# Attention stage: score columns taken out of the mixing product, scores formed on GpSimd, composition steps moved

## Chip, cores and metric

The kernel runs on one core of one Trainium2 chip. The metric is device time in microseconds (us): the median of several runs, with one further execution profiled.

## What is computed

Two transformer layers in one kernel. The change lies in the second layer's attention, and in the projection ahead of it:

```python
xn = _ln(x, g1, b1)                                   # b=4, n=1024, 256 wide, H=16 heads of 16
q = _lin(xn, Wq, bq).reshape(b, n, H, HD) / np.sqrt(HD)
k = _lin(xn, Wk, bk).reshape(b, n, H, HD)
score = softmax(einsum('bihd,bjhd->bhij', q, k), axis=-1)
v = _lin(xn, Wv, bv).reshape(b, n, R, HD)             # R=8 value rows
out = einsum('bhij,bjrd->bihrd', score, v)
qv = _lin(xn, Wqv, bqv).reshape(b, n, H, 1, QK) / np.sqrt(QK)
comp = concatenate([broadcast(qv), out], axis=-1) @ Ws.T + bs
comp = softmax(comp, axis=3)                          # over the 8 rows
out = (comp * out).sum(axis=3).reshape(b, n, DIM)
```

So for each batch, head and query, 8 rows of 16 mixed values are formed, each row gets a score (its dot product with the 16 entries of `Ws` that belong to `out`, plus a part from `qv`), and the rows are summed with the softmax of these 8 scores.

## The kernel before

Stages follow each other with a barrier between them: first layer, experts, `stage_project` (line 1265), `stage_attention` (line 1608), `stage_tail`. All matmul data of the attention sits in SBUF; the queues of the engines (TensorE, DVE = VectorE, ScalarE, GpSimd = POOL, SyncE = SP) each run their own instructions in order and wait on semaphores.

**The projection** makes for each token a row `values` of width `V_WIDTH` = 154: 128 values (8 rows x 16), 8 score columns (`V_SCORE`), a column of ones (`V_ONE`), a column of nothing, and 16 query columns (`V_QUERY`). The score columns exist because `fold` (line 1318) multiplies `Wv` and `bv` by `Ws` beforehand: three multiplies (line 1324) and three reductions (line 1330) on DVE. With them the mixing product delivers the scores of the mixed rows along with the rows, because the dot product with `Ws` is linear.

**The attention** works on 64 heads (4 batches x 16). One head has 8 query tiles of 128; a step of the pipeline (`steps`, line 1683) has 8 slots and handles several heads at once: the maxima of head u, the scores and their exponential of head u-1, the mixing of head u-2, the composition of head u-3. Six steps or so at the ends are written out, the 56 heads between them run in a loop (`Fori`) whose semaphore counts depend on the trip.

In a slot t TensorE issues, in this order: a pair of products for the maxima (`max_tile`, line 1797, working two tiles ahead), a pair for the scores (line 1807), and the mixing of query tile t (line 1832): 8 f32 products, `prob` as weights (128x128), `values[:, ..., 0:V_USED]` with `V_USED` = 137 columns streaming. In slot 6 (`SPREAD_SLOT`) a transpose (line 1846) of the split maxima stands between scores and mixing, and the maxima product comes last; in slot 7 the maxima product stands in the middle of the mixing, after 4 of 8 products.

DVE reads the maxima of each slot out of PSUM (`read_max`, line 1899, two reductions). After slot 1's reads (`COMPOSE_SLOT` = 1) comes `composition`: reciprocal of the sums (1929), scores times reciprocal (1933), plus the query part (1936), row maximum (1940), subtract (1942). ScalarE takes the exponential in slot 2 (1879). After slot 3's reads comes `composition_weights` (1948 to 1954). After slot 5's reads comes `split_max` (1904 to 1914), which the transpose waits for, and ahead of slot 6's reads `spread_max` (1918), which the next maxima product waits for.

GpSimd waits for the weights and forms the weighted sum of the 8 rows: a multiply of 128x1024 (1763), adds of 512 and 256 (1770) and the last one of 128 into `attended` (1774). ScalarE copies the mixed rows out of PSUM in three groups (1867), the last one at the end of the step; the first group's copy waits until the composition of the head two before is done.

Of the kernel before, what the change touches and what calls it, by code (L numbers as in the profile page):

```python
# [1255 lines left out]


V_ALL = ROWS_V * HEAD_DIM
V_SCORE, V_ONE, V_QUERY = V_ALL, V_ALL + ROWS_V, V_ALL + ROWS_V + 2
V_WIDTH = V_QUERY + HEADS  # L1260
V_USED = V_ONE + 1
SPLITS = 3
# [2 lines left out]
def stage_project(nc, x_in, h_d, parts_d, values_d, mod_d, w):  # L1265
# [6 lines left out]
    with ExitStack() as ctx:  # L1272
# [20 lines left out]
        wqv = sb("wqv", [P, KT, HEADS * QUERY_V])  # L1293
        bqv = sb("bqv", [P, HEADS * QUERY_V])
        ws = sb("ws", [P, QUERY_V + HEAD_DIM + 1])
        prod_v = sb("prod_v", [P, KT + 1, V_ALL])
        fold_in, fold_step, power_ready, folded = (
            room.sem("fold_in"), room.sem("fold_step"), room.sem("power_ready"), room.sem("folded"))

# [18 lines left out]
        def fold(vec):  # L1318
            step = Steps(vec, fold_step)
            step.n = 4  # L1320
            vec.wait_ge(fold_in, 16 * 6)

            for n, source in enumerate([raw[:, k, 0:V_ALL] for k in range(KT)] + [v_bias[:, 0:V_ALL]]):
                vec.tensor_tensor(prod_v[:, n].rearrange("p (r d) -> p r d", d=HEAD_DIM),
                                  source.rearrange("p (r d) -> p r d", d=HEAD_DIM),
                                  ws[:, QUERY_V:QUERY_V + HEAD_DIM].unsqueeze(1).to_broadcast([P, ROWS_V, HEAD_DIM]),
                                  ALU.mult).then_inc(fold_step, step.one())
            step.wait()
            for n, out in enumerate([raw[:, k, V_SCORE:V_ONE] for k in range(KT)] + [v_bias[:, V_SCORE:V_ONE]]):
                vec.tensor_reduce(out, prod_v[:, n].rearrange("p (r d) -> p r d", d=HEAD_DIM), X_AXIS,  # L1330
                                  ALU.add).then_inc(fold_step, step.one())

            query = [(wqv[:, k], raw[:, k, V_QUERY:]) for k in range(KT)] + [(bqv[:], v_bias[:, V_QUERY:])]
            for source, out in query:
                vec.tensor_tensor(source.rearrange("p (h n) -> p h n", n=QUERY_V),
                                  source.rearrange("p (h n) -> p h n", n=QUERY_V),
                                  ws[:, 0:QUERY_V].unsqueeze(1).to_broadcast([P, HEADS, QUERY_V]),
                                  ALU.mult).then_inc(fold_step, step.one())
            step.wait()
            for source, out in query:  # L1340
                vec.tensor_reduce(out, source.rearrange("p (h n) -> p h n", n=QUERY_V), X_AXIS,
                                  ALU.add).then_inc(fold_step, step.one())
            step.wait()
            for source, out in query:
                vec.tensor_scalar(out, out, float(QUERY_V) ** -0.5, None, ALU.mult).then_inc(fold_step, step.one())
            step.wait()
            vec.tensor_scalar(v_bias[:, V_QUERY:], v_bias[:, V_QUERY:], ws[:, QUERY_V + HEAD_DIM:], None,
                              ALU.add).then_inc(fold_step, step.one())
            vec.tensor_copy(w_v[0][:], raw[:]).then_inc(fold_step, step.one())
            step.wait()  # L1350
            vec.tensor_tensor(w_v[1][:], raw[:], w_v[0][:].bitcast(F32), ALU.subtract).then_inc(folded, 1)
# [253 lines left out]
                trips(vec, trip_of)  # L1605


def stage_attention(nc, parts_d, values_d, attended, tail):

# [13 lines left out]
    GROUPS = -(-TILES // GROUP)  # L1625
    AHEAD = 2
    SPREAD_SLOT = TILES - AHEAD
    COMPOSE_SLOT = 1
    with ExitStack() as ctx:
        room = Room(nc, ctx, "at")  # L1630
        sb, sem = room.sb, room.counter
# [9 lines left out]
        recip, weight = sb("recip", [P, TILES]), sb("weight", [P, TILES, ROWS_V])  # L1641
        row_max, row_sum = sb("row_max", [P, TILES]), sb("row_sum", [P, TILES])
        product = sb("product", [P, TILES, ROWS_V, HEAD_DIM])
        max_ps = [room.ps(f"max{n}", [P, 512]) for n in range(HALVES)]
        score_ps = [room.ps(f"score{n}", [P, SEQ]) for n in range(2)]
        out_ps = [room.ps(f"out{n}", [P, 512]) for n in range(2)]
        turned_ps = max_ps[0][:].bitcast(BF16)[:, 0:P]

        values_in = room.sem("values_in")
        constants, const_step = room.sem("constants"), room.sem("const_step")  # L1650
        q_in, k_in = [sem(f"q_in{n}") for n in range(SLOTS)], [sem(f"k_in{n}") for n in range(SLOTS)]
        max_full = [sem(f"max_full{n}") for n in range(HALVES)]
# [55 lines left out]
        with nc.Block() as block:  # L1708
            @block.sync
            def _(sp):  # L1710
                def load(head):
# [3 lines left out]
                    for n, (q_part, k_part) in enumerate(((0, 0), (1, 0), (2, 0), (0, 1), (1, 1), (0, 2))):  # L1715
                        for which, part, stack, landed in ((0, q_part, q_stack, q_in), (1, k_part, k_stack, k_in)):
                            sp.dma_start(stack[head.slot][n * HEAD_DIM:(n + 1) * HEAD_DIM, :],
                                         parts_d[which, b, part, bass.ds(h * HEAD_DIM, HEAD_DIM), :]
                                         ).then_inc(landed[head.slot], 16)

                load(Head(0, 0))
                load(Head(0, 1))
                sp.dma_start(values[:], values_d.rearrange("(t p) n -> p t n", p=P)).then_inc(values_in, 16)
# [14 lines left out]
            def _(pool):  # L1738
# [13 lines left out]
                pool.memset(product[:, 0, 0, 0:1], 0.0).then_inc(constants, 1)  # L1752
                ahead.gpsimd(pool)
                sums = Steps(pool, pool_step)

                def step_of(u, number):
                    head = stages(u, number)[3]
                    if head is None:
                        return
                    b, h = head.number // HEADS, head.number % HEADS  # L1760
                    pool.wait_ge(weight_ready, head.at(1, 1))
                    pool.wait_ge(composed, head.at(1, 0))
                    pool.tensor_tensor(product[:].rearrange("p t r d -> p t (r d)").rearrange("p t (r d) -> p t r d", d=HEAD_DIM),  # L1763
                                       mixed[head.half][:, :, 0:V_ALL].rearrange("p t (r d) -> p t r d", d=HEAD_DIM),
                                       weight[:].unsqueeze(3).to_broadcast([P, TILES, ROWS_V, HEAD_DIM]),
                                       ALU.mult).then_inc(pool_step, sums.one())
                    n = ROWS_V // 2
                    while n > 1:
                        sums.wait()
                        pool.tensor_tensor(product[:, :, 0:n], product[:, :, 0:n], product[:, :, n:2 * n],  # L1770
                                           ALU.add).then_inc(pool_step, sums.one())
                        n //= 2
                    sums.wait()
                    pool.tensor_tensor(attended[:, bass.ds(b * TILES, TILES), bass.ds(h * HEAD_DIM, HEAD_DIM)],
                                       product[:, :, 0], product[:, :, 1], ALU.add).then_inc(composed, 1)
                    sums.restart()
# [110 lines left out]
            def _(vec):  # L1887
# [3 lines left out]
                def step_of(u, number):  # L1891
# [31 lines left out]
                    def composition():  # L1923
# [6 lines left out]
                        step.wait()  # L1930
                        if number is None or head.offset > 0:
                            vec.wait_ge(composed, head.at(1, 0))
                        vec.tensor_tensor(weight[:], m[:, :, V_SCORE:V_ONE], column(recip[:], TILES, ROWS_V),
                                          ALU.mult).then_inc(vec_step, step.one())
                        step.wait()
                        vec.tensor_tensor(weight[:], weight[:],
# [20 lines left out]
                    for t in range(TILES):  # L1957
# [4 lines left out]
                            read_max(*work)  # L1962
                        if composing and t == COMPOSE_SLOT:
                            composition()
                        if composing and t == COMPOSE_SLOT + 2:
                            composition_weights()
                        if maxima and t == SPREAD_SLOT - 1:
                            split_max()
# [488 lines left out]
def network(nc, x, c_t, wmod0, wmod1, ga_hidden, ga_qk, ga_out, ga_ln_cols, ga_v_bias, ga_gate_bias, ga_b_out,  # L2457
# [25 lines left out]
    with nc.sbuf_tensor("attended", [P, BATCH * TILES, DIM], F32) as attended, ExitStack() as tail_ctx:  # L2483
        tail = TailWeights(nc, tail_ctx, mod_cols, dict(
            WfT=WfT, Wr1T=Wr1T, Wr2T=Wr2T, W_rT=W_rT, W_kT=W_kT, W_vT=W_vT, bf=bf, br2=br2, cols=tail_cols))
        stage_attention(nc, parts, values, attended, tail)
        clear_semaphores(nc)
        stage_tail(nc, attended, h, x_moe, out, mod, tail)

# [48 lines left out]
```

## Time and profile before

| | us |
|---|---|
| median of 3 runs | 3564.89 (3562.59 to 3565.04) |
| the profiled execution | 3565.09 |
| its span, first to last instruction | 3563.3 |
| TensorE busy (18240 products) | 3139.5 (88%) |
| TensorE weight loads | 2589.5 (73%) |
| DVE busy | 2303.4 (65%) |
| ScalarE busy | 1317.5 (37%) |
| GpSimd busy | 575.7 (16%) |

The first maxima product of the attention starts at 1743.4 us and the last weighted sum ends at 3198.4, so the stage is two fifths of the span. A product's record begins when it is issued and lasts over its whole latency; records of consecutive products overlap. What a product costs in a row of products is therefore the distance from start to start, not the duration in the record. Shares of busy time are means over stages with different limits.

### The profile page before, as it was taken

To read this page: it belongs to the slowest core of one execution; us is meant where nothing else is said; L and a number is where in the kernel's file an instruction comes from. 1 tells how busy PE (TensorE), PEld (TensorE's weight loads), DVE (VectorE), ACT (ScalarE), POOL (GpSimd) and SP (SyncE) were. 2 spreads that over 40 slices of the span, in tenths; PEclk is the share of its full clock that TensorE was granted. 3 is DMA by queue.
4 is the path that set the end of the run, shared out by engine and by line. 5 is a ranking of instruction groups with operands and counts; after the bars stand their busy time and mean duration, and the time that the engine had idled before them with its cause. 6 is when DMAs were issued, how large, how long until landed. Compare 5 with 4: busy or idle time off the path is not lost. (4 is left out here: it accounts for less than half of the span.)

```text
span 3563.3 us, 54815 instructions
## 1 busy us (share of the span) xinstructions
PE 3139.5 (88%) x18240; PEld 2589.5 (73%) x18240; DVE 2303.4 (65%) x4893; ACT 1317.5 (37%) x1835; POOL 575.7 (16%) x559
## 2 busy tenths in 40 slices
PE   4998957999999999935699999999999999986766
PEld 2776755788777877724388888888888888875665
DVE  4776647667666766578666666666666666636776
ACT  1444433223222322213344444444444444434443
POOL 0110110000000000033011111111111111123443
PEclk7999978999999999956699999999999999997888
DMA  3010024223222322133400000000000000001111
GB/s 113 19 36 18 24 85 133 86 72 99 84 87 74 95 86 80 63 106 130 140 16 18 18 18 18 18 18 18 18 18 18 18 18 18 15 13 51 50 50 38
DMA packets 144558, 186.71 MB, mean 52 GB/s; under 512 B 25252, under 2 KB 88356, under 8 KB 143916
## 3 DMA queue, kind: packets, MB, share of 16 engines
q1 hardware_dynamic: 143708, 184.68, 16.9%
q8 instruction: 69, 1.13, 0.1%
q10 hardware_dynamic: 720, 0.40, 0.1%
q14 instruction: 61, 0.50, 0.0%
HBM read 147.76 MB, written 33.03 MB: 51 GB/s over the span
## 5 line engine op out<-in xcount | busy, mean ns | idle before, releaser
L1832 PEld LDWEIGHTS at_out<-at_values,at_prob 128*128 128x128 f32 x8192 | 1034.1, 189 | 79.2 <-issue 0.6
L1832 PE MATMUL at_out<-at_values,at_prob 128*128 (+1 forms) x8192 | 1053.0, 280 | 0.0
L1899 DVE TENSOR_REDUCE at_half_max<-at_max 128x1 f32<-128x512 f32 x1024 | 659.0, 686 | 425.4 <-PE at_max L1797 419.6
L1874 ACT ACTIVATE at_prob<-at_score 128x1024 f32<-128x1024 f32 x512 | 523.7, 1023 | 746.3 <-PE at_score L1807 744.5
L1092 ACT ACTIVATE moe_hidden<-moe_hidden,moe_b 128x512 f32<-128x512 f32 x320 | 219.4, 688 | 655.0 <-PE moe_hidden L125 594.3
L1797 PE MATMUL at_max<-at_k_stack,at_q_stack 96*128 96x512 bf16 x1024 | 324.2, 386 | 26.3 <-DMA at_k_stack<-parts_dram 15.4
L1763 POOL TENSOR_TENSOR at_product<-at_mixed,at_weight 128x1024 f32<-128x1024 f32 x64 | 123.3, 1926 | 1141.7 <-DVE at_weight L1954 1141.7
L1807 PE MATMUL at_score<-at_q_stack,at_k_stack 120*128 120x512 bf16 x1024 | 306.7, 380 | 0.4 <-ACT at_prob L1874 0.4
L123 PE MATMUL moe_hidden<-moe_x_t_hi,moe_w_hi 128*128 128x512 f32 x640 | 256.5, 401 | 25.5 <-PEq L922 21.0
L1208 DVE TENSOR_TENSOR moe_hidden<-moe_hidden,moe_spread 128x512 f32<-128x512 f32 x256 | 176.7, 690 | 150.5 <-ACT moe_hidden L1092 147.5
L124 PE MATMUL moe_hidden<-moe_x_t_lo,moe_w_hi 128*128 128x512 f32 x640 | 255.2, 399 | 0.0
L125 PE MATMUL moe_hidden<-moe_x_t_hi,moe_w_lo 128*128 128x512 f32 x640 | 254.7, 398 | 0.0
L124 PE MATMUL moe_y<-moe_scaled_lo,moe_w_hi 128*128 128x512 f32 x640 | 253.7, 396 | 0.0
L123 PE MATMUL moe_y<-moe_scaled_hi,moe_w_hi 128*128 128x512 f32 x640 | 253.2, 396 | 0.0
L125 PE MATMUL moe_y<-moe_scaled_hi,moe_w_lo 128*128 128x512 f32 x640 | 253.0, 395 | 0.0
L1214 DVE TENSOR_TENSOR moe_scaled_lo<-moe_hidden,moe_scaled_hi 128x512 fp32r<-128x512 f32 x320 | 221.8, 693 | 11.0
L1212 DVE CAST moe_scaled_hi<-moe_hidden 128x512 fp32r<-128x512 f32 x320 | 137.0, 428 | 117.2 <-PE moe_y L125 105.2
L1807 PEld LDWEIGHTS at_score<-at_q_stack,at_k_stack 120*128 120x128 bf16 x1024 | 98.6, 97 | 97.5 <-issue 2.4
L123 PEld LDWEIGHTS moe_hidden<-moe_x_t_hi,moe_w_hi 128*128 128x128 f32 x640 | 121.2, 189 | 57.3 <-issue 28.5
L1797 PEld LDWEIGHTS at_max<-at_k_stack,at_q_stack 96*128 96x128 bf16 x1024 | 99.1, 97 | 74.9 <-DVE at_half_max L1899 47.0
L123 PEld LDWEIGHTS moe_y<-moe_scaled_hi,moe_w_hi 128*128 128x128 f32 x640 | 120.1, 188 | 34.4 <-DVE moe_scaled_lo L1214 5.0
L124 PEld LDWEIGHTS moe_hidden<-moe_x_t_lo,moe_w_hi 128*128 128x128 f32 x640 | 121.4, 190 | 28.3
(362 smaller groups left out, 4784.5 us busy)
## 6 DMA issues: line engine op xcount, KB each, us to landing
moe_spread<-expert_weights_dram SPq DMA_DIRECT2D x512, 128.0 KB, 2.9
parts_dram<-pj_parts SPq DMA_DIRECT2D x16, 768.0 KB, 3.5
at_q_stack<-parts_dram SPq DMA_DIRECT2D x384, 32.0 KB, 1.7
at_k_stack<-parts_dram SPq DMA_DIRECT2D x384, 32.0 KB, 1.7
moe_x<-x_ga_dram SPq DMA_DIRECT2D x16, 512.0 KB, 4.3
moe_load_staging<-in_moe_w_dram SPq DMA_DIRECT2D x16, 512.0 KB, 5.0
ga_x_ln<-in_x_dram SPq DMA_DIRECT2D x4, 1024.0 KB, 5.6
ga_x_res<-in_x_dram SPq DMA_DIRECT2D x4, 1024.0 KB, 5.3
```

Of the source, the lines that this page charges most:

```text
L123: pe.matmul(out, w_hi, m_hi, start=first, stop=False)
L124: pe.matmul(out, w_hi, m_lo, start=False, stop=False)
L125: return pe.matmul(out, w_lo, m_hi, start=False, stop=last)
L1092: act.activation(hidden[:, q % 2], hidden_ps[q % 2][:], ACT.Silu, bias=b1[:, q:q + 1]).then_inc(hidden_ready, 1)
L1208: vec.tensor_tensor(hidden[:, q % 2], hidden[:, q % 2], spread[q % RING][:], ALU.mult).then_inc(vec_step, step.one())
L1212: vec.tensor_copy(scaled[0][:, q % LAG], hidden[:, q % 2]).then_inc(vec_step, step.one())
L1214: vec.tensor_tensor(scaled[1][:, q % LAG], hidden[:, q % 2], scaled[0][:, q % LAG].bitcast(F32), ALU.subtract).then_inc(scaled_ready, 1)
L1797: pe.matmul(max_ps[half][:], q_stack[head.slot][0:STACK, t * P:(t + 1) * P], k_stack[head.slot][0:STACK, half * 512:(half + 1) * 512], sta ...
L1807: mm = pe.matmul(score_ps[j % 2][:, half * 512:(half + 1) * 512], k_stack[head.slot][0:FULL, j * P:(j + 1) * P], q_stack[head.slot][0:FULL ...
L1832: mm = pe.matmul(bank[:, place:place + V_USED], prob[head.half][:, j, t * P:(t + 1) * P], values[:, b * TILES + j, 0:V_USED], start=(j == ...
L1874: act.activation(prob[scoring.half][:, t], score_ps[t % 2][:], ACT.Exp).then_inc(prob_ready, 1)
L1899: vec.tensor_reduce(half_max[:, t, half:half + 1], max_ps[half][:], X_AXIS, ALU.max).then_inc(max_read, 1)
```

## The change

1. The 8 score columns go: `V_SCORE` is removed, `V_USED` falls from 137 to 129 and `V_WIDTH` from 154 to 146. The fold of `Ws` into `Wv` and `bv` (lines 1323 to 1331) is taken out.
2. The 16 entries of `Ws` are loaded once, spread over all partitions (`score_row`), by a DMA ahead of the first heads' loads on SP's queue.
3. GpSimd forms the scores per head: it waits until all three groups of the mixed rows are copied, multiplies them by `score_row` into `product` (128x1024), and adds in halves along the 16 entries (512, 256, 128 elements, and the last 64 into `dots`). After that it waits for the weights as before.
4. The composition on DVE takes `dots` instead of the score columns and waits for `dots_ready`. It stands after slot 4's reads instead of slot 1's, ScalarE's exponential of the weights in slot 5 instead of 2, and the weights' last four operations after slot 7's reads instead of slot 3's. So the weighted sum starts only behind `split_max` and `spread_max` of the same step.

```diff
-V_SCORE, V_ONE, V_QUERY = V_ALL, V_ALL + ROWS_V, V_ALL + ROWS_V + 2
+V_ONE, V_QUERY = V_ALL, V_ALL + 2
...
-            for n, source in enumerate([raw[:, k, 0:V_ALL] for k in range(KT)] + [v_bias[:, 0:V_ALL]]):
-                vec.tensor_tensor(prod_v[:, n].rearrange("p (r d) -> p r d", d=HEAD_DIM),
...
-                vec.tensor_reduce(out, prod_v[:, n].rearrange("p (r d) -> p r d", d=HEAD_DIM), X_AXIS,
-                                  ALU.add).then_inc(fold_step, step.one())
...
-    COMPOSE_SLOT = 1
+    COMPOSE_SLOT, WEIGHTS_SLOT = 4, TILES - 1
...
+                sp.dma_start(score_row[:], ws_in[0, QUERY_V:QUERY_V + HEAD_DIM].partition_broadcast(P)
+                             ).then_inc(score_row_in, 16)
                 load(Head(0, 0))
                 load(Head(0, 1))
...
                     b, h = head.number // HEADS, head.number % HEADS
+                    pool.wait_ge(mixed_ready, head.at(GROUPS, GROUPS))
+                    pool.wait_ge(composed, head.at(1, 0))
+                    pool.tensor_tensor(product[:],
+                                       mixed[head.half][:, :, 0:V_ALL].rearrange("p t (r d) -> p t r d", d=HEAD_DIM),
+                                       score_row[:].unsqueeze(1).unsqueeze(1).to_broadcast([P, TILES, ROWS_V, HEAD_DIM]),
+                                       ALU.mult).then_inc(pool_step, sums.one())
+                    n = HEAD_DIM // 2
+                    while n > 1:
+                        sums.wait()
+                        pool.tensor_tensor(product[:, :, :, 0:n], product[:, :, :, 0:n], product[:, :, :, n:2 * n],
+                                           ALU.add).then_inc(pool_step, sums.one())
+                        n //= 2
+                    sums.wait()
+                    pool.tensor_tensor(dots[:], product[:, :, :, 0], product[:, :, :, 1],
+                                       ALU.add).then_inc(dots_ready, 1)
+                    pool.wait_ge(dots_ready, head.at(1, 1))
                     pool.wait_ge(weight_ready, head.at(1, 1))
-                    pool.wait_ge(composed, head.at(1, 0))
...
-                        vec.tensor_tensor(weight[:], m[:, :, V_SCORE:V_ONE], column(recip[:], TILES, ROWS_V),
+                        vec.wait_ge(dots_ready, head.at(1, 1))
+                        vec.tensor_tensor(weight[:], dots[:], column(recip[:], TILES, ROWS_V),
...
-                        if composing and t == COMPOSE_SLOT + 2:
+                        if composing and t == WEIGHTS_SLOT:
                             composition_weights()
```

## Rows read from the trace of the kernel before

**Rows 1.** Stretch table: us, then PE, PEld, DVE, ACT, POOL busy, PEclk, DMA, GB/s

```profile
2200.00:2600.00 400.00, 399.72 (x2906) 336.97 (x2905) 257.98 (x577) 172.29 (x218) 78.67 (x72) 1.00 0.07 18
```

**Rows 2.** Page, costliest groups: the mixing product; count, busy, mean ns, idle before

```profile
L1832 PE MATMUL at_out<-at_values,at_prob 128*128 (+1 forms) x8192 | 1053.0, 280 | 0.0
```

**Rows 3.** Timeline, TensorE over slot 1 of one looped step: start us, us, instructions

```profile
2517.66 0.60 PE L1797 MATMUL at_max<-at_k_stack,at_q_stack 96*128 96x512 bf16 x2
...
2518.53 2.03 PE L1832 MATMUL at_out<-at_values,at_prob 128*128 x16
...
2520.40 0.60 PE L1797 MATMUL at_max<-at_k_stack,at_q_stack 96*128 96x512 bf16 x2
```

**Rows 4.** Stretch table, a stretch of the projection

```profile
1573.00:1576.00 3.00, 0.90 (x6) 0.74 (x6) 2.59 (x8) 1.14 (x2) 1.67 (x4) 1.00 0.00 0
```

**Rows 5.** Timeline, TensorE in that stretch: the value projection's products

```profile
1574.36 0.28 PE L124 MATMUL pj_bank<-pj_w_v_lo,pj_x_t_hi 128*128 128x154 f32 x1
...
1574.81 0.27 PE L125 MATMUL pj_bank<-pj_w_v_hi,pj_x_t_lo 128*128 128x154 f32 x1
```

**Rows 6.** Timeline, DVE: the composition of one looped step and the read after it

```profile
2519.40 0.20 DVE L1929 RECIPROCAL at_recip<-at_mixed 128x8 f32<-128x8 f32 x1
2519.74 0.23 DVE L1933 TENSOR_TENSOR at_weight<-at_mixed,at_recip 128x64 f32<-128x64 f32 x1
...
2521.05 1.28 DVE L1899 TENSOR_REDUCE at_half_max<-at_max 128x1 f32<-128x512 f32 x2
```

**Rows 7.** Timeline, slot 3's reads and GpSimd's weighted sum, first and last operation

```profile
2523.55 1.29 DVE L1899 TENSOR_REDUCE at_half_max<-at_max 128x1 f32<-128x512 f32 x2 [1.23 <-PE at_max L1797]
...
2525.82 1.93 POOL L1763 TENSOR_TENSOR at_product<-at_mixed,at_weight 128x1024 f32<-128x1024 f32 x1 [17.32 <-DVE at_weight L1954]
...
2530.31 0.46 POOL L1774 TENSOR_TENSOR attended<-at_product 128x128 f32 x1 [0.42 <-POOL at_product L1770]
```

**Rows 8.** Timeline, slot 5 to the transpose: TensorE's product, last split operation, transpose

```profile
2506.42 0.60 PE L1797 MATMUL at_max<-at_k_stack,at_q_stack 96*128 96x512 bf16 x2
...
2509.18 0.17 DVE L1908 CAST at_max_cols<-at_q_max 128x8 bf16<-128x8 f32 x1
...
2509.59 0.22 PE L1846 MATMUL at_max<-at_ident,at_max_cols 128*128 128x128 bf16 x1
```

**Rows 9.** Timeline, the stage's first head, where the transpose waits for the split

```profile
1756.17 0.17 DVE L1908 CAST at_max_cols<-at_q_max 128x8 bf16<-128x8 f32 x1
1756.40 0.29 PE L1846 MATMUL at_max<-at_ident,at_max_cols 128*128 128x128 bf16 x1 [2.01 <-DVE at_max_cols L1908]
```

**Rows 10.** Timeline, slot 7 into slot 0: DVE's reads, TensorE's first maxima product

```profile
2513.79 2.66 DVE L1899 TENSOR_REDUCE at_half_max<-at_max 128x1 f32<-128x512 f32 x4 [0.51 <-PE at_max L1797]
...
2514.74 0.78 PE L1797 MATMUL at_max<-at_k_stack,at_q_stack 96*128 96x512 bf16 x2
```

**Rows 11.** Groups by shape, GpSimd in the attention stage: count, busy, mean ns, idle before

```profile
L1763 POOL TENSOR_TENSOR at_product<-at_mixed,at_weight 128x1024 f32<-128x1024 f32 x64 | 123.3, 1926 | 1141.7 <-DVE at_weight L1954 1141.7
L1770 POOL TENSOR_TENSOR at_product<-at_product 128x512 f32<-128x512 f32 x64 | 81.1, 1267 | 5.0
L1770 POOL TENSOR_TENSOR at_product<-at_product 128x256 f32<-128x256 f32 x64 | 46.2, 722 | 5.0
...
L1774 POOL TENSOR_TENSOR attended<-at_product 128x128 f32 x56 | 25.5, 455 | 23.4 <-POOL at_product L1770 23.4
```

**Rows 12.** Groups by shape, GpSimd: a plain two-input operation of 1024 elements

```profile
L2135 POOL TENSOR_TENSOR tl_h<-tl_h,tw_f_bias 128x1024 f32<-128x1024 f32 x8 | 18.7, 2358 | 8.7 <-DMA tl_h<-h_dram 8.7
```

**Rows 13.** Timeline, the first product behind the attention stage

```profile
3207.98 3.67 PE L2205 MATMUL tl_bank<-tw_ident,tl_att 128*128 128x128 f32 x16 [17.18 <-DMA tl_att<-attended]
```

**Rows 14.** Timeline, DVE in the projection: the fold's first operation, first kept one

```profile
1551.37 0.48 DVE L1324 TENSOR_TENSOR pj_prod_v<-pj_raw,pj_ws 128x128 f32<-128x128 f32 x2
...
1552.68 1.28 DVE L1335 TENSOR_TENSOR pj_wqv<-pj_wqv,pj_ws 128x512 f32<-128x512 f32 x2
```

**Rows 15.** Timeline, SP's queue in the projection: the load of the same row

```profile
1524.61 0.43 SPq L1308 DMA_DIRECT2D pj_ws<-in_Ws_dram  x1
```

More of the change, by code:

```diff
@@ L1295, in stage_project @@
         ws = sb("ws", [P, QUERY_V + HEAD_DIM + 1])
-        prod_v = sb("prod_v", [P, KT + 1, V_ALL])
         fold_in, fold_step, power_ready, folded = (
@@ L1321, in fold @@
             vec.wait_ge(fold_in, 16 * 6)
-            for n, source in enumerate([raw[:, k, 0:V_ALL] for k in range(KT)] + [v_bias[:, 0:V_ALL]]):
-                vec.tensor_tensor(prod_v[:, n].rearrange("p (r d) -> p r d", d=HEAD_DIM),
[L1325 to L1329, printed above, removed]
-                vec.tensor_reduce(out, prod_v[:, n].rearrange("p (r d) -> p r d", d=HEAD_DIM), X_AXIS,
-                                  ALU.add).then_inc(fold_step, step.one())
             query = [(wqv[:, k], raw[:, k, V_QUERY:]) for k in range(KT)] + [(bqv[:], v_bias[:, V_QUERY:])]
@@ L1605, in _, with stage_attention @@
                 trips(vec, trip_of)
-def stage_attention(nc, parts_d, values_d, attended, tail):
+def stage_attention(nc, parts_d, values_d, attended, tail, ws_in):
     ALL = BATCH * HEADS
@@ L1643, in stage_attention @@
         product = sb("product", [P, TILES, ROWS_V, HEAD_DIM])
+        score_row, dots = sb("score_row", [P, HEAD_DIM]), sb("dots", [P, TILES, ROWS_V])
         max_ps = [room.ps(f"max{n}", [P, 512]) for n in range(HALVES)]
@@ L1647, in stage_attention @@
         turned_ps = max_ps[0][:].bitcast(BF16)[:, 0:P]
-        values_in = room.sem("values_in")
+        values_in, score_row_in, dots_ready = room.sem("values_in"), room.sem("score_row_in"), sem("dots_ready")
         constants, const_step = room.sem("constants"), room.sem("const_step")
@@ L1754, in _ @@
                 sums = Steps(pool, pool_step)
+                pool.wait_ge(score_row_in, 16)
                 def step_of(u, number):
@@ L2485, in network @@
             WfT=WfT, Wr1T=Wr1T, Wr2T=Wr2T, W_rT=W_rT, W_kT=W_kT, W_vT=W_vT, bf=bf, br2=br2, cols=tail_cols))
-        stage_attention(nc, parts, values, attended, tail)
+        stage_attention(nc, parts, values, attended, tail, Ws)
         clear_semaphores(nc)
```

## The prediction

> **What bounds the kernel now.** I read the stretches first: between 2200 and 2600 us TensorE is busy 399.72 of 400 us at a granted clock of 1.00 (2.4 GHz), DVE 258, ScalarE 172, GpSimd 79 [rows 1]. So in the head loop of the attention stage the time is TensorE's, and another engine matters only where TensorE waits for it. Next the page's costliest groups: the mixing product of line 1832 has 8192 records [rows 2]; the code issues 64 heads x 8 query tiles x 8 key tiles = 4096 products, so each f32 product is two passes. Then the timeline of one slot: the pair for the maxima starts at 2517.66, the 16 mixing passes at 2518.53, the next slot at 2520.40 [rows 3]. A slot is 2.74 us, its mixing 1.87 us, so 1.87/16 = 116.9 ns a pass. These three are the frame; all below asks what a pass will cost and who then makes TensorE wait.
>
> **The mixing product, 137 to 129 columns.** If the pass is paid by its columns, it falls to 116.9 x 129/137 = 110.1 ns; that is the lower bound, and 116.9 (nothing gained) the upper. But each pass also needs its own 128x128 f32 weights, and the value projection shows what these cost when the stream is short enough not to hide them: at a granted clock of 1.00 [rows 4] its products of 154 columns start at 1574.36 and, four products later, at 1574.81 [rows 5], 0.45/4 = 112.5 ns each. A 154-column single pass can't be its stream's price there, since 274 column steps of the mixing product (137 twice) take 116.9; so I read it as the weight load's floor. I carry 112 ns, because it lies above 110.1 and the slower of the two sets the pace: 8192 x (116.9 - 112) = **40.1 us gained**, 0.08 us a slot, new slot 2.66 us. The Trainium skill ("TensorE: Matmul & The Clock Gate", section "Back-to-back issue gap") gives a gap of columns/2.4 + 2.5 ns, and its section "LDWEIGHTS" 128/1.2 = 107 ns for a load; by these the pass would be 2 x 129/2.4 + 2.5 = 110 ns and the load hidden, against the row's 112.5. No row here decides it; it is a rival below.
>
> **The composition, moved from slot 1 to slot 4.** DVE works in order, and the composition now stands between the reading of the maxima of slot 4 and of slot 5, right before the splitting of the maxima, for which TensorE waits with a transpose (line 1846). Today, from the start of the slot's maxima product (2517.66) to the first read after the composition (2521.05) it is 3.39 us [rows 3, 6]. The added wait for the dot products stands in it. Between the reciprocal's end (2519.60) and the next operation (2519.74) there are 0.14 us, in which one wait on a loop-dependent count already stands [rows 6]: one more costs 0 to 0.14; I take 0.11. So 3.50 us. Without it the read would start 2.66 + 0.41 = 3.07 us after the slot's start (0.41: the read at 2523.55 against a slot start at 2520.40 + 2.74) [rows 3, 7]. The reads of slot 5 are 0.43 us late. The split ends today at 2509.18 + 0.17 = 2509.35, 2.93 us after slot 5 begins (2506.42), and the transpose starts at 2509.59, 3.17 us after it [rows 8]. From a split's end to a transpose that waits for it are 0.06 us (1756.34 to 1756.40) [rows 9]. After: 2.93 + 0.43 + 0.06 = 3.42, while TensorE is there at 3.17 - 0.08 = 3.09: **a new stall of 0.33 us a head**, on TensorE's own path. Bounds from the wait: 0.22 to 0.36. Behind the transpose all mixing of slot 6 is queued. I count the 56 heads of the rolled loop: 18.5 us lost (the few unrolled heads at the same price would add 2).
>
> **The weights, moved from slot 3 to slot 7.** Their four DVE operations now stand between the reads of slot 7 and of the next slot 0. At that place TensorE already waits for DVE: the first maxima product of slot 0 takes 0.78 us instead of 0.60 [rows 3, 10]. This wait starts from slot 7's maxima product, which stands in the middle of the mixing, so the 8 passes behind it lose their gain: 8 x 4.9 ns x 61 = 2.4 us. The weights delay the reads of slot 0 by 0.98 us at most (2525.82 - 2523.55 = 2.27 from the reads' start to GpSimd's, less 1.29 of reading) [rows 7]. Those reads end today at 2513.79 + 2.66 = 2516.45 [rows 10], so then at 2517.43; the second product of slot 1 that needs the last of them stands 0.2 us behind 2517.58 (2517.66 less 0.08). It is covered, with 0.3 us to spare, and would cost what it is over that. ScalarE's small exponential goes from slot 2 to slot 5, where ScalarE is idle more than half the time [rows 1]: nothing.
>
> **GpSimd.** Per head it now adds one 128x1024 multiply, adds of 512, 256 and 128 elements, and a last one of 64, ahead of the weighted sum. The multiply lies between 1.93 us (line 1763) and 2.36 (a plain two-input 128x1024) [rows 11, 12]; the operands here are read in full, so 2.36. The adds by the same sizes: 1.27 + 0.72 + 0.46 [rows 11], the last some 0.32 (extrapolated from the last two). With gaps between dependent steps 5.5 us. Off TensorE's path this costs nothing as long as it is in time: from the start of slot 0 (2514.74) the weights are ready and GpSimd starts 2513.79 + 2.27 = 2516.06, at 1.3 us; the weighted sum takes 4.95 (2525.82 to 2530.77) [rows 7, 10]; the next head's dots, with two more waits, end at about 12.0 us. They are wanted at slot 4's start (2.92 - 0.08 + 3 x 2.66 = 10.8) plus 2519.74 - 2517.66 = 2.1: 12.9 us. **Slack 0.9 us.** ScalarE waits for the weighted sum (6.3 us) only in slot 3, about 10: covered. While the maxima are split and spread GpSimd is now idle; today the last add (2530.31 to 2530.77) runs beside the next split [rows 7]. What that costs the split lies between 0 and these 0.46 us; no row shows a looped split without it, and I take 0.
>
> **Ends.** The last head's dots have nothing to hide behind: TensorE sits idle 17.18 us around the stage's end until the result is loaded back [rows 13], so +5.4 us (0.1 us less than the 5.5 since the reciprocal runs beside them). The fold of the score columns, from 1551.37 to the next kept operation at 1552.68, leaves DVE just ahead of the projection [rows 14]: 0 to 1.3 us, I take -1.3. The score row's broadcast load stands in SP's queue ahead of the first heads' loads; the same row's load takes 0.43 us to issue today [rows 15]: +0.5. The projection's narrower products gain nothing if the weight load is their price.
>
> **Sum**, against the profiled run, 3565.1 us (span 3563.3 and 1.8 around it; 0.2 above the median): -40.1 + 18.5 + 2.4 + 5.4 - 1.3 + 0.5 = -14.6, so 3550.5, or **3550** beside the median. Own range of this case, with 111 to 113 ns and a stall of 0.22 to 0.36: 3541 to 3561.
>
> **Rivals.** (a) *The pass is paid by its columns*, 110 ns: gain 8192 x 7 = 57; slot 2.63, so the reads are 0.46 late and the stall 0.40: 22; half-mix 3.5; ends 4.6: 3538. For it: a pass today is two streams and little else, as far as its rows tell. By the two sections of the Trainium skill named above it would be so. Chance 0.13. (b) *No new stall*, since the register work of the composition is done ahead while DVE waits: 3550 - 18.5 = 3532. Against it: the 0.14 us gap in each looped composition. Chance 0.07. (c) *The pass doesn't get shorter*: the weights for a pass can only be loaded once the pass before has begun, and load and hand-over fill 116.9 ns already. Then the slot stays 2.74, the reads are 0.35 late, the transpose waits 0.17: +9.5, ends +4.6: 3579. For it: I have the 112 ns only from products in another format and a short burst. Chance 0.13. (d) *The dots come late*, the slower side's main mechanism: DVE waits for GpSimd in slot 4, and with it the reads, the split and TensorE, one for one. It decides from a dot chain of 6.4 us on (5.5 + 0.9). The adds work on runs of 8, 4, 2 and 1 elements at steps of 16, where the rows I price them by have runs of 16 and more [rows 11]; at one and a half times 2.77 us they would be 0.5 late, 3577; at twice, 1.9 late x 56, 3655. For it: these short runs stand in no row. Against: the 128-element add with runs of 16 lies on the line of the longer ones (1.27, 0.72, 0.46). Chance 0.15.
>
> **How the numbers follow.** The forecast has 0.52. The range 3532 to 3579 takes in (a), (b), (c) and the mild end of (d) and leaves out the rest of (d). A measurement here tells 0.2% (7 us) from no change: faster means under 3558, slower over 3572. Faster: nine tenths of the forecast, (a) and (b), 0.67; slower: (c) and most of (d), 0.24; same 0.09.
>
> **What would show it.** The profile after should have 16 mixing passes in 1.79 us (1.76 for (a), 1.87 for (c)); the transpose of line 1846 starting 3.4 us after slot 5, with idle time put down to DVE's split; a dot chain of about 5.5 us on GpSimd, and on DVE's weight operation no wait for GpSimd (a wait there is (d)); a head's period of about 22.0 us instead of 22.3; 5 us more at the stage's end. I am wrong if the adds on GpSimd don't go by element count, or if the split isn't what the transpose waits for.

## The result, and the profile after

| | before | after |
|---|---|---|
| median, us | 3564.55 (4 runs, 3562.59 to 3565.04) | 3544.8 (4 runs, 3541.68 to 3549.84) |
| ratio to before (95%) | | 0.9947 (0.9930 to 0.9964) |
| the profiled execution, and its span | 3565.09, 3563.3 | 3549.84, 3547.9 |
| mixing pass in the head loop, start to start, ns | 116.9 | 111.6 |
| one head of the loop, us | 22.19 | 21.72 |
| transpose behind the start of slot 5, us, mean | 3.17 | 3.16 |

The change makes the kernel half a per cent faster: about 20 us by the medians, 15 in the two profiled executions. Forecast was 3550 beside the median, so the median came out 5 us lower. The head loop is still TensorE's. The stretch table of after for the stretch of [rows 1] (us; PE, PEld, DVE, ScalarE, GpSimd busy; granted clock; DMA):

```profile
2200.00:2600.00 400.00, 398.91 (x2965) 332.75 (x2964) 263.33 (x590) 174.68 (x221) 170.30 (x167) 1.00 0.07 19
```

2965 products in place of 2906 went through in 400 us. GpSimd's share has doubled, 170 instead of 79, and TensorE's idle time has grown from 0.28 to 1.09. Both sides of the change are in this one line. The mixing product on the page (count | busy, mean ns of a record), and one slot on the timeline, which answers to [rows 2, 3]:

```profile
L1840 PE MATMUL at_out<-at_values,at_prob 128*128 (+1 forms) x8192 | 1013.9, 276 | 0.0
...
2488.54 1.95 PE L1840 MATMUL at_out<-at_values,at_prob 128*128 x16
...
2490.32 0.60 PE L1805 MATMUL at_max<-at_k_stack,at_q_stack 96*128 96x512 bf16 x2
```

The mean of a record hardly moved (280 to 276 ns). It is a latency, and shows nothing of the gain. The 16 passes, from 2488.54 to 2490.32, take 1.78 us; they took 1.87.

What the move costs TensorE stands between slot 4 and the transpose. The timeline of after, two successive heads, TensorE and DVE (slot 4's product, the composition's first two operations, slot 5's product, slot 5's reads, the split's last cast, the transpose):

```profile
2495.63 0.60 PE L1805 MATMUL at_max<-at_k_stack,at_q_stack 96*128 96x512 bf16 x2
2497.26 0.19 DVE L1937 RECIPROCAL at_recip<-at_mixed 128x8 f32<-128x8 f32 x1
2497.48 0.23 DVE L1942 TENSOR_TENSOR at_weight<-at_dots,at_recip 128x64 f32<-128x64 f32 x1
...
2498.28 0.60 PE L1805 MATMUL at_max<-at_k_stack,at_q_stack 96*128 96x512 bf16 x2
...
2498.80 1.28 DVE L1907 TENSOR_REDUCE at_half_max<-at_max 128x1 f32<-128x512 f32 x2
...
2501.13 0.17 DVE L1916 CAST at_max_cols<-at_q_max 128x8 bf16<-128x8 f32 x1
...
2501.37 0.22 PE L1854 MATMUL at_max<-at_ident,at_max_cols 128*128 128x128 bf16 x1
...
2517.26 0.60 PE L1805 MATMUL at_max<-at_k_stack,at_q_stack 96*128 96x512 bf16 x2
...
2518.88 0.19 DVE L1937 RECIPROCAL at_recip<-at_mixed 128x8 f32<-128x8 f32 x1
...
2519.30 0.23 DVE L1942 TENSOR_TENSOR at_weight<-at_dots,at_recip 128x64 f32<-128x64 f32 x1 [0.22 <-DVE at_recip L1937]
...
2519.91 0.60 PE L1805 MATMUL at_max<-at_k_stack,at_q_stack 96*128 96x512 bf16 x2
...
2520.61 1.28 DVE L1907 TENSOR_REDUCE at_half_max<-at_max 128x1 f32<-128x512 f32 x2
...
2522.94 0.17 DVE L1916 CAST at_max_cols<-at_q_max 128x8 bf16<-128x8 f32 x1
2523.17 0.23 PE L1854 MATMUL at_max<-at_ident,at_max_cols 128*128 128x128 bf16 x1
```

In the first head the reads of slot 5 start 3.17 us after slot 4 and the transpose 3.09 us after slot 5: TensorE waits for nothing. In the second it is 3.35 and 3.26 by the lines (3.34 and 3.25 unrounded), and the transpose starts 0.06 us behind the last cast. The loop has four kinds of heads that repeat; their transposes start 3.25, 3.16, 3.16 and 3.09 us after slot 5. The list of waits in the 400 us (us, times, the longest) puts this wait down to the split:

```profile
PEld at_max L1854 <- DVE at_max_cols L1916: 7.2, 18, 0.5
```

This is idle time of the weight load, which runs ahead of the products, so not all of it is lost: the same wait comes to 4.4 us in a kernel below whose transposes are not late.

GpSimd's new chain in one head, with the slot 0 that its slack is counted from, then a line of the groups by shape (the add of 128 elements; count | busy, mean ns) and the last head of the stage:

```profile
2484.79 0.83 PE L1805 MATMUL at_max<-at_k_stack,at_q_stack 96*128 96x512 bf16 x2
...
2491.34 2.16 POOL L1756 TENSOR_TENSOR at_product<-at_mixed,at_score_row 128x1024 f32<-128x1024 f32 x1
...
2493.58 2.54 POOL L1763 TENSOR_TENSOR at_product<-at_product 128x512 f32<-128x512 f32 x3
...
2496.20 0.29 POOL L1767 TENSOR_TENSOR at_dots<-at_product 128x64 f32<-128x64 f32 x1
...
L1763 POOL TENSOR_TENSOR at_product<-at_product 128x128 f32<-128x128 f32 x64 | 25.5, 398 | 5.0
...
3172.11 0.29 POOL L1767 TENSOR_TENSOR at_dots<-at_product 128x64 f32<-128x64 f32 x1
...
3172.53 0.23 DVE L1942 TENSOR_TENSOR at_weight<-at_dots,at_recip 128x64 f32<-128x64 f32 x1 [5.09 <-POOL at_dots L1767]
```

In the looped head the dots are ready at 2496.49 and taken at 2497.48 (the fence before): 0.99 us in hand (0.98 to 1.25 over the four kinds of heads), and the weight operation shows no wait for GpSimd. At the stage's end it waits 5.09 us.

**Where the time went, by stretches** of the two profiled executions (us, each the distance between a first and a last instruction of the stretch):

| stretch | before | after | change | forecast |
|---|---|---|---|---|
| up to the projection (code unchanged) | 1519.31 | 1521.59 | +2.28 | 0 |
| projection | 209.06 | 209.90 | +0.84 | -1.3 |
| projection's end to attention's start | 7.80 | 10.72 | +2.92 | 0 |
| attention's start to first maxima product | 7.20 | 7.61 | +0.41 | +0.5 |
| first to last product of the attention | 1447.15 | 1416.69 | -30.46 | -19.2 |
| last product to last GpSimd operation | 7.88 | 12.99 | +5.11 | +5.4 |
| behind it (code unchanged) | 364.88 | 368.41 | +3.53 | 0 |
| sum | | | -15.37 | -14.6 |

So the sum came out closer than its terms, by luck: the loop gained 11 us more than forecast, and other stretches lost 10 of it. The two unchanged stretches differ by 5.8 us without an instruction changed. Over all the kernels of this study the last one varies between 364.6 and 370.2 us and the first between 1515.8 and 1521.6; between two executions of the kernel after (this one and the one at the end of the experiments: 1517.37 and 367.86) they differ by 4.8. So these 5.8 us tell nothing of the change. Without them it brings 21.2 us, near the 20 of the medians, where 14.6 were forecast.

### The profile page after: what moved, and what is told of

Read it like the earlier page. It is cut to its first block and busy times, and to the rows that moved or that the text cites. A ratio compares the mean times of both kernels' runs of the same rounds, so it can differ in the third digit from the quotient of the medians.

```text
span 3547.9 us, 55251 instructions
## 1 busy us (share of the span) xinstructions
PE 3111.1 (88%) x18240; PEld 2555.4 (72%) x18240; DVE 2299.8 (65%) x4887; ACT 1317.7 (37%) x1835; POOL 885.2 (25%) x879
## 5 line engine op out<-in xcount | busy, mean ns | idle before, releaser
L1840 PEld LDWEIGHTS at_out<-at_values,at_prob 128*128 128x128 f32 x8192 | 999.5, 192 | 74.9 <-issue 0.7
L1840 PE MATMUL at_out<-at_values,at_prob 128*128 (+1 forms) x8192 | 1013.9, 276 | 0.0
L977 POOL TENSOR_TENSOR moe_columns<-moe_columns 128x4 f32<-128x4 f32 x8 | 11.3, 1407 | 779.5 <-DVE moe_columns L1128 779.5
L1756 POOL TENSOR_TENSOR at_product<-at_mixed,at_score_row 128x1024 f32<-128x1024 f32 x64 | 138.6, 2165 | 72.8 <-ACT at_mixed L1875 64.7
```

The lines of the kernel that those rows point to most:

```text
L1756: pool.tensor_tensor(product[:], mixed[head.half][:, :, 0:V_ALL].rearrange("p t (r d) -> p t r d", d=HEAD_DIM), score_row[:].unsqueeze(1). ...
L1840: mm = pe.matmul(bank[:, place:place + V_USED], prob[head.half][:, j, t * P:(t + 1) * P], values[:, b * TILES + j, 0:V_USED], start=(j == ...
```

## The experiments

**The move alone.** Theory: the gain is the narrower pass alone, and the move is no gain by itself. In the kernel before, with its score columns:

```diff
-    COMPOSE_SLOT = 1
+    COMPOSE_SLOT, WEIGHTS_SLOT = 4, TILES - 1
...
-                        if composing and t == COMPOSE_SLOT + 2:
+                        if composing and t == WEIGHTS_SLOT:
```

> The kernel before with nothing but the moved steps: composition after slot 4's reads, weights after slot 7's; the score columns stay in the mixing product. My theory: the move by itself brings nothing, since the slot stays 2.74 us and the split ends at most 0.1 us later than the transpose can wait: a looped head's period goes from 22.187 us to 22.19 to 22.25, the time up by 0 to 4 us. The rival that the move frees DVE or GpSimd of something (the last add that runs beside the split) says a shorter period, 22.1 or less. If the stall of the forecast (0.33 us a head) came from the move alone, the period would be 22.4 to 22.5.

Measured: 3564.79 us in one run, beside 3563.66 for the kernel before (7 runs, 3562.61 to 3566.73); a head takes 22.19 us, as before. Its timeline (slot 4's product, reciprocal, slot 5's product and reads, transpose):

```profile
2501.27 0.59 PE L1797 MATMUL at_max<-at_k_stack,at_q_stack 96*128 96x512 bf16 x2
...
2502.89 0.19 DVE L1929 RECIPROCAL at_recip<-at_mixed 128x8 f32<-128x8 f32 x1
...
2504.00 0.60 PE L1797 MATMUL at_max<-at_k_stack,at_q_stack 96*128 96x512 bf16 x2
...
2504.43 1.28 DVE L1899 TENSOR_REDUCE at_half_max<-at_max 128x1 f32<-128x512 f32 x2
...
2507.17 0.22 PE L1846 MATMUL at_max<-at_ident,at_max_cols 128*128 128x128 bf16 x1
```

The move costs nothing and gains nothing: the reads start 0.43 us after slot 5's product, hardly later than without a composition there (0.41), and the transpose stays at 3.17. In slot 4 the composition starts 1.62 us after the slot's product (2502.89 less 2501.27). In slot 1 of the kernel before it was 1.74 (2519.40 less 2517.66) [rows 3, 6]. This 0.12 us is part of the answer to why the stall was forecast too large. In slot 1 the reciprocal starts 0.03 us behind the end of the last read, in slot 4 0.08 us before it; what makes the difference, the runs don't settle.

**The pass with 113 columns.** Theory: the weight load sets the 112 ns; rival (a): the columns do. In seven of eight key tiles the first value row is left out, so part of the sum is missing from the result:

```diff
+                            low = HEAD_DIM if j else 0
-                            mm = pe.matmul(bank[:, place:place + V_USED], prob[head.half][:, j, t * P:(t + 1) * P],
-                                           values[:, b * TILES + j, 0:V_USED], start=(j == 0), stop=(j == TILES - 1))
+                            mm = pe.matmul(bank[:, place + low:place + V_USED], prob[head.half][:, j, t * P:(t + 1) * P],
+                                           values[:, b * TILES + j, low:V_USED], start=(j == 0), stop=(j == TILES - 1))
```

> The changed kernel, but in 7 of the 8 key tiles the mixing product leaves out the first value row, so those passes stream 113 columns instead of 129 (the first value row then holds one key tile of eight; this part of the computation is changed). Weight-load floor (my theory): the pass stays at 111 to 112 ns, 16 passes in 1.79 us, the head's period stays at 21.7 us. Paid by columns (the rival): 111.6 x 113/129 = 98 ns for seven passes of eight, 1.5 us off a head, time down by some 95 us.

Measured: 3535.77 us in one run; the passes lie mostly 111 or 112 ns apart, 110.5 in the mean; one slot on the timeline:

```profile
2502.12 1.94 PE L1841 MATMUL at_out<-at_values,at_prob 128*128 x16
2503.89 0.60 PE L1805 MATMUL at_max<-at_k_stack,at_q_stack 96*128 96x512 bf16 x2
```

1.77 us for 16 passes, against 1.78 with 129 columns. From 137 to 129 columns a pass lost 5.2 ns, from 129 to 113 only 1.1. A pass that is paid by its columns would have lost about 12 in the mean by the expectation's 98 ns. Only the distance from a slot's third pass to its fourth comes that near, 99 ns; from then on they are 112 apart. So rival (a) falls: below about 130 columns something else than the columns sets a floor. The trace of the kernel before has it with half the columns, in the experts, where the router's f32 products stream 64 columns against 128x128 f32 weights (a stretch at a granted clock of 1.00):

```profile
961.71 1.89 PE L1002 MATMUL moe_misc<-moe_w_r,moe_x 128*128 128x64 f32 x16
```

After the first two, these passes start 112 ns apart as well; 16 of them take 1.89 us with the last one's latency, where 16 of 129 columns take 1.95. What every such pass still has is its own f32 weight load. That the floor is this load is an inference: no run changes the load.

**The weighted sum beside the split.** The prediction had priced the overlap of GpSimd's work with the split at nothing. The rival: GpSimd's operations hold up the split, and the place of the weights is what the change lives by. In the kernel after:

```diff
-    COMPOSE_SLOT, WEIGHTS_SLOT = 4, TILES - 1
+    COMPOSE_SLOT, WEIGHTS_SLOT = 2, 4
```

> The changed kernel with the composition after slot 2's reads and the weights after slot 4's: nothing of the composition stands ahead of the split any more, the dots are in time (wanted 7.3 us after slot 0 starts, ready at about 6), but the weighted sum now runs while the maxima are split. Theory 1, the two engines don't hinder each other: no stall at the transpose, the period falls from 21.71 to 21.57 us, time 8 us below the changed kernel. Theory 2, DVE's operations with two SBUF inputs and its casts wait for the GpSimd operation that is under way: the split ends 0.5 to 1.1 us later, the transpose with it, the period is 22.1 to 22.7 us, time 20 to 60 us above the changed kernel. The Trainium skill, SBUF — State Buffer, section Who interferes with whom, says theory 2.

Measured: 3621.52 us (3619.79 to 3624.63), ratio to before 1.0164 (1.0147 to 1.0181); a head takes 22.94 us and the transpose starts 4.38 us after slot 5, 1.30 late. That is more than theory 2 expected (22.1 to 22.7 us a head, 20 to 60 us above the kernel after; it is 77). With the composition early and the sum at once the change is slower than the kernel before. Its timeline in the split, and the split's subtraction by groups, here and in the kernel after (count | busy, mean ns):

```profile
2486.84 2.08 POOL L1778 TENSOR_TENSOR at_product<-at_product 128x512 f32<-128x512 f32 x2
2486.97 1.16 DVE L1922 TENSOR_TENSOR at_q_max<-at_q_max,at_max_cols 128x8 f32<-128x8 f32 x1
2488.17 0.17 DVE L1916 CAST at_max_cols<-at_q_max 128x8 bf16<-128x8 f32 x1
2488.38 0.57 DVE L1922 TENSOR_TENSOR at_q_max<-at_q_max,at_max_cols 128x8 f32<-128x8 f32 x1
...
2489.21 0.23 PE L1854 MATMUL at_max<-at_ident,at_max_cols 128*128 128x128 bf16 x1 [1.14 <-DVE at_max_cols L1916]
...
L1922 DVE TENSOR_TENSOR at_q_max<-at_q_max,at_max_cols 128x8 f32<-128x8 f32 x34 | 29.4, 864 | 1.2
```

```profile
L1922 DVE TENSOR_TENSOR at_q_max<-at_q_max,at_max_cols 128x8 f32<-128x8 f32 x36 | 6.1, 168 | 1.2
```

A subtraction of 8 elements takes 864 ns instead of 168. The first one starts 0.13 us after GpSimd's add of 512 and ends at 2488.13; that add lasts 1.26 us and ends at about 2488.10. The second ends with the add of 256 behind it (2488.95 and 2488.92). So DVE waits for GpSimd's whole operation. The Trainium skill ("SBUF — State Buffer", section "Who interferes with whom") says that a DVE operation with two inputs in SBUF takes the second through a read port that it shares with GpSimd, and that the shared pair of ports is an exclusive lock. The rows agree, at 0.7 us a subtraction.

The casts keep their 0.17 us here, but those beside an add start just ahead of it (the one at 2488.17 ahead of the add of 256), so they show nothing of a wait. In the kernel before, the first cast of each looped head starts inside GpSimd's last add, which ends at 2530.77 in this head [rows 7]:

```profile
2530.55 0.24 DVE L1908 CAST at_max_cols<-at_q_max 128x8 bf16<-128x8 f32 x1
```

It ends at 2530.79, right behind the add. In one looped head of four this cast is so stretched, to between 0.23 and 0.28 us, and each time it ends 0.03 us behind the add. With the move alone, where the sum lies elsewhere, no cast takes over 0.174. So the casts wait too, as the expectation had it.

**The composition in two parts.** Theory: the stall that is left comes from the composition's length between two reads. In the kernel after, the row maximum and the subtraction go behind the spread of slot 6, the exponential with them:

```diff
-                        if composing and t == COMPOSE_SLOT + 1:
+                        if composing and t == SPREAD_SLOT:
                             act.wait_ge(weight_shifted, composing.at(1, 1))
...
+                    def composition_shift():
+
                         step.wait()
                         vec.tensor_reduce(row_max[:], weight[:], X_AXIS, ALU.max).then_inc(vec_step, step.one())
...
                             spread_max()
+                        if composing and t == SPREAD_SLOT:
+                            composition_shift()
```

> The changed kernel with the last two operations of the composition (row maximum and subtraction, 0.25 us each) moved behind the spreading of the maxima in slot 6, the exponential of the weights from slot 5 to slot 6. Theory: what is left of the stall at the transpose (0.08 us a head on average, and 0.06 us in the first mixing pass behind it) goes: the transpose starts 3.09 us after slot 5 in every looped head, the period falls from 21.71 to 21.57 us, time 6 to 9 us below the changed kernel. Rival: the two operations delay the reads of slot 6 and through them slot 0's product, period 21.7 or more.

Measured: 3537.03 us (3534.65 to 3539.43), ratio to before 0.9922 (0.9905 to 0.9939). A head takes 21.57 us, 0.14 less than after, and every transpose starts 3.09 us after slot 5. The timeline, and the wait for the split over 400 us:

```profile
2490.15 0.17 DVE L1916 CAST at_max_cols<-at_q_max 128x8 bf16<-128x8 f32 x1
...
2490.47 0.22 PE L1854 MATMUL at_max<-at_ident,at_max_cols 128*128 128x128 bf16 x1
...
PEld at_max L1854 <- DVE at_max_cols L1916: 4.4, 19, 0.2
```

The split now ends 0.15 us before the transpose starts, where a transpose that waits starts 0.06 us behind it. What the kernel after still lost to the composition is thereby measured end to end: 21.715 - 21.571 = 0.144 us a head, 8 us over 56. The stage's end pays 2.4 us of it back: the head before the last gets its weights later, and GpSimd starts the last head's dots 3.2 us after the last product instead of 0.8.

**Dots made late.** Theory: about 1 us is in hand, and what goes over them costs TensorE one for one (rival (d)). In the kernel after, the 1024 multiply is done twice:

```diff
+                    sums.wait()
+                    pool.tensor_tensor(product[:],
+                                       mixed[head.half][:, :, 0:V_ALL].rearrange("p t (r d) -> p t r d", d=HEAD_DIM),
+                                       score_row[:].unsqueeze(1).unsqueeze(1).to_broadcast([P, TILES, ROWS_V, HEAD_DIM]),
+                                       ALU.mult).then_inc(pool_step, sums.one())
```

> The changed kernel with the 1024-element multiply of the dot chain done twice (same result), 2.17 + 0.07 us more per head. In the changed kernel the dots are ready 11.70 us after slot 0 starts and are taken at 12.69, so 0.99 us is in hand. Theory (rival d of the prediction): the dots come 1.25 us late, DVE waits for GpSimd in slot 4, and the reads, the split and the transpose are late by as much, one for one: period 21.71 to 22.9 or 23.0 us, time 3615 to 3625 us. Rival: the wait is taken up by idle time between slots 4 and 6, period under 22.2, time under 3575 us.

Measured: 3613.59 us in one run; a head takes 22.93 us. Its timeline and DVE's wait for the dots:

```profile
2482.78 0.29 POOL L1772 TENSOR_TENSOR at_dots<-at_product 128x64 f32<-128x64 f32 x1
2483.11 0.23 DVE L1947 TENSOR_TENSOR at_weight<-at_dots,at_recip 128x64 f32<-128x64 f32 x1 [1.37 <-POOL at_dots L1772]
...
2486.98 0.23 PE L1859 MATMUL at_max<-at_ident,at_max_cols 128*128 128x128 bf16 x1 [1.15 <-DVE at_max_cols L1921]
...
DVE at_weight L1947 <- POOL at_dots L1772: 24.2, 18, 1.5
```

The second multiply, with the gap between the two, adds 2.25 us; less the 1.09 in hand in the mean of the four kinds of heads that is 1.16 late, and the head grew from 21.715 to 22.934, by 1.22. So rival (d)'s mechanism is real and its price about one for one from that point. It didn't come about because the dot chain is 5.15 us long.

**The row of the values store.** The store writes a token's `V_WIDTH` f32, which the change makes 584 B instead of 616. Theory: this is the 2.9 us at the projection's end. Rows of 616 and 640 B, in the kernel with the composition in two, by columns that nothing uses:

```diff
-V_ONE, V_QUERY = V_ALL, V_ALL + 2
+V_ONE, V_QUERY = V_ALL, V_ALL + 10
```

(`V_ALL + 16` for 640 B.)

> The composition in two parts as before, and the rows of values padded from 146 back to 154 columns (616 bytes) with columns of nothing; the mixing product still takes 129. Theory: the rows of 584 bytes are what makes the store of the values land late, so with 616 bytes the store lands after 4.4 us again, the attention starts 7.8 to 8.2 us after the projection's last operation instead of 10.7, and the projection is 1 us shorter: time 3 to 5 us below the same kernel with 146 columns. Rival: the later start is due to something else in the new stage (the extra load, more code), and stays 10.5 to 11 us.

> The same with 160 columns, rows of 640 bytes. If it is rows that don't fill whole 64-byte pieces that cost, these land at least as early as 616 bytes, under 4.4 us, and the attention starts 7.5 to 8 us after the projection; if it is only the odd length 584, the same as 616 bytes; time within 2 us of it.

> The changed kernel once more, on the same chip as the other three: period of a looped head 21.71 us, store of the values landing after 7 us or more, attention starting 10.5 to 11 us after the projection; time 3540 to 3550 us, 7 us above the composition in two parts.

Measured, from issue to landing, for the kernel after, 616 B and 640 B in turn; each line counts the four stores of the rows and the attention's one load of them, which is the maximum:

```profile
DMA to landing us min/median/max: 7.3/8.4/11.8
```

```profile
DMA to landing us min/median/max: 4.6/4.9/12.0
```

```profile
DMA to landing us min/median/max: 3.5/3.6/11.5
```

The four stores alone have medians of 8.2, 4.9 and 3.6 us; in the kernel before, with 616 B, it is 4.9 too.

And the last store and the attention's first load on SP's queue, for the kernel after and 640 B:

```profile
1731.51 0.37 SPq L1410 DMA_DIRECT2D values_dram<-pj_values  x1
...
1742.20 0.36 SPq L1711 DMA_DIRECT2D at_score_row<-in_Ws_dram  x1
```

```profile
1725.79 0.37 SPq L1410 DMA_DIRECT2D values_dram<-pj_values  x1
...
1732.66 0.36 SPq L1711 DMA_DIRECT2D at_score_row<-in_Ws_dram  x1
```

The gap falls from 10.7 us to 8.0 (616 B) and 6.9 (640 B): the narrower row is what makes the store land later. 640 B land earlier than 616, so 584 is not an odd case by itself; why the length matters stays open. The expectation for 616 B was 3 to 5 us less; in the time it can't be told: 3535.72 us (3533.88 to 3537.65; ratio 0.9916, 0.9900 to 0.9933) and 3536.59 (3533.82 to 3538.23; 0.9919, 0.9903 to 0.9936) beside 3537.03 for the same kernel with 584 B. The kernel after, run beside them, had 3543.42 us (3539.28 to 3544.28; 0.9936, 0.9919 to 0.9952), a head of 21.71 us and the gap at 10.99 again. All three kernels with the composition in two lie below it and below the kernel before, by 6 to 8 us and by 27 to 30.

## Why the prediction was right, point by point

- **The pass.** Right in size: 112 ns carried, 111.6 measured, 8192 x 5.24 = 42.9 us instead of 40.1. Right in reason as far as the runs go: there is a floor that fewer columns don't lower, and the load is what is left to set it. By the two sections of the Trainium skill that the prediction weighed, the estimate is 110 ns with the load of 107 hidden; the first of them calls its formula the gap of an isolated product, and says that in a stream of loads and products both set the spacing. Measured are 111.6, and almost no return from fewer columns, which agrees with the latter. Rival (c) falls with it.
- **The stall at the transpose**, the term that was mis-sized: 0.33 us a head forecast, 0.14 measured (0.08 of it ahead of the transpose, the rest in the first passes behind it, which start 0.21 instead of 0.16 us apart and 0.08 instead of 0.06 behind the transpose). That is 8 us instead of 18.5. Mechanism, place and the 0.06 us from split to transpose were right. The step that came out too long is "from the start of the slot's maxima product to the first read after the composition it is 3.39 us" [rows 3, 6]. That row was one of the loop's four kinds of heads and the slowest (3.29, 3.29, 3.38, 3.29 in turn before the change), and slot 1's; in slot 4 the composition starts 0.12 us sooner, which the move alone shows as well. And the wait for the dots cost 0.09 us in three heads of four and nothing in the fourth, where 0.11 was taken. In all the stretch was forecast at 3.50 us and is 3.34, 3.25, 3.25 and 3.17. Rival (b) is nearer to it in this term than the forecast, but not for its reason: a wait remained, and only the composition in two parts removed it.
- **The half of slot 7's mixing that gains nothing.** Right: slot 0's first product takes 0.83 us instead of 0.78 [rows 10]. Per head the loop's account closes: 128 passes x 5.24 ns = 0.67, less 0.14 and 0.04, is 0.49; the head fell by 0.47.
- **GpSimd.** Multiply 2.165 us (2.36 taken from [rows 12]; the bounds 1.93 to 2.36 hold), adds of 1.26, 0.72 and 0.40, last one 0.29. The chain is 5.15 us, forecast 5.5; 0.99 us in hand, forecast 0.9. The short runs cost nothing extra: the add of 128 elements in runs of 2 takes 398 ns, less than the 455 of [rows 11]. That was rival (d)'s only ground.
- **The overlap of GpSimd and the split.** The forecast of nothing holds for TensorE: in the kernel before the last add stretches a cast by up to 0.11 us in one head of four, but every looped transpose starts 3.17 us after slot 5. That the weights belong in slot 7 because of this wait was not seen. With the sum in full beside the split, the transpose is 1.30 us late, more than the pass's whole gain of 0.67 us a head.
- **Ends.** Last head +5.11, forecast +5.4; the score row's load +0.41, forecast +0.5. The fold's removal did bring the projection's first products 1.28 us nearer to its start, but the projection as a whole didn't get shorter: +0.84 here, +0.2 in the second execution of the kernel after (209.27 us). It is bound by something else by its end, which no run here looked for. The store's landing, +2.9, was missed: the prediction asked what narrower rows do to the products and not what they do to their DMA.
- **The prediction's own figures.** With its bounds (111 to 113 ns, a stall of 0.22 to 0.36) its sum gives 3537 to 3560, not 3541 to 3561. The period that it puts at 22.3 us before is 22.19.
- What makes the stretches with unchanged code vary stays open; so does what starts the composition earlier in slot 4 than in slot 1.

## What to carry to other kernels

Take the price of a step from all kinds of heads that a loop has, and from the slot that it will stand in; the one row taken here was 0.1 us too long, a third of the term. Narrowing the moving side of an f32 product pays only down to a floor, here 112 ns a pass. When work goes to GpSimd, look which two-input operations and casts of DVE will run beside it: it isn't GpSimd's busy share that costs, but the one short operation on the path that must wait for a whole long one.

## What the runs showed of the hardware that was not expected

- **An f32 pass has a floor, and it follows the clock.** At a granted clock of 1.00 (2.4 GHz) passes with 129, 113 and 64 columns settle at 112 ns. The value projection's products of 154 columns, 112.5 ns apart at 1.00 [rows 5], start every 0.21 us at 0.50 (1.2 GHz; stretch table, then TensorE's timeline of the kernel before):

```profile
1723.00:1727.00 4.00, 4.00 (x21) 4.00 (x20) 1.09 (x4) 0.00 (x0) 0.00 (x0) 0.50 0.52 197
...
1723.12 0.41 PE L125 MATMUL pj_bank<-pj_w_v_hi,pj_x_t_lo 128*128 128x154 f32 x1
1723.33 0.41 PE L123 MATMUL pj_bank<-pj_w_v_hi,pj_x_t_hi 128*128 128x154 f32 x1
```

Not every f32 instruction has it: the experts' transposes (line 995), with 128x128 f32 weights and 128 columns, start 108 to 109 ns apart at 1.00.

- **A store's landing depends on a few bytes of its row**: 8.2 us in the median for 584 B, 4.9 for 616, 3.6 for 640, with the narrowest row the slowest.
- **A DVE subtraction of 8 elements can take 1.16 us** when a GpSimd add of 512 began just before it. A cast waits too: in the kernel before, one that starts inside GpSimd's last add ends with it (0.24 us instead of 0.17).
